# Audio tower on one core: sample loads in 16 and 15 partitions, another order of loads, ln_g and ln_b applied on the way out of the accumulator

## The chip, the core and the metric

The kernel runs on one core of a Trainium2 chip. The metric is the device time of one execution in microseconds. The core has five engines with queues of their own: TensorE (PE, with its weight loads PEld), VectorE (DVE), ScalarE (ACT), GpSimd (POOL) and SyncE (SP). SP, ACT and POOL issue transfers, which up to 16 transfer engines carry out.

## The reference

The input `x` is (256, 16000) float32. Each clip is padded by 384 zeros and cut into 32 frames of 512 samples, 8192 frames in all. What is computed, per frame of 512 channels:

```python
h = einsum('bfh,kh->bfk', frames, D)                 # D: orthonormal DCT, 512 x 512
x = layernorm(layernorm(h), ln_g, ln_b)              # (x - mu) / sqrt(var + eps) * g + b
q, k, v = x @ wq + bq, x @ wk + bk, x @ wv + bv      # 8 heads of 64
qp, kp = x @ wqp + bqp, x @ wkp + bkp                # 8 heads of 12 numbers
logits = q.k / 8 - pscale * |qp - kp|^2              # over the 32 frames of a clip
h = h + softmax(logits) @ v @ wo + bo
y = layernorm(h)
h = h + y @ W[bin of y[..., 0]]                      # one of 8 matrices of 512 x 512
```

## The kernel before

Part one goes through 16 blocks of 512 frames (16 clips), `T` = 4 tiles of 128 frames each. Part two sorts the frames by expert and runs 71 tiles of 128 frames through the expert matrices. Matrix products are done in three passes of split float32: every operand has a "high" part rounded to the faster format (written by ScalarE) and a "low" part, the rest (written by VectorE).

The order of work is written out by hand, engine by engine, with semaphores. Block 0 has a setup stretch ahead of it; blocks 0 and 1 and the last one are unrolled, the others are a loop. Within block i the engines also prepare block i + 1.

- Samples. `load_samples` (L319) on SP waits until the eight `folded` steps of every earlier block are done, then loads block a into `xs`. For each of the four clips of a tile there is one transfer to 31 partitions (`xs[32 * c:32 * c + 31, :, :]`, four rows of 2 KB each); a fifth one brings the last 128 samples of each clip to partitions 31, 63, 95, 127.
- Fold. GpSimd's `fold_tile` (L410) waits for all five transfers of a block and forms sum and difference of each frame's halves; TensorE transposes them (`transpose_frames`), ScalarE and VectorE make the high and low parts (`frames_high`, `frames_low`), `dct` multiplies, `h_out` and `h_stats` give h and its statistics, GpSimd's `z_scale` the scale, `z_tiles` z.
- z. `transpose_z` puts a quarter of z into `qk[cc % 2]`, `z_high` and `z_low` read it there and write `zt_h` and `zt_l`.
- ln_g and ln_b are folded into the weights: in the setup, wq, wk, wv and the point weights are scaled row by row as they are split, 20 small ScalarE and 20 VectorE instructions besides `wo`'s; products of `ln_b` with all five raw weights (`shift_row`, L1107, and the loop at L1136) give rows, which ScalarE copies to `v` and 14 tiny products turn into columns for the biases; `value_out` at L1161 then gives the bias that goes into `out_bias`.
- Order on SP in the setup: `small`, samples of block 0, `raw_dct`, wq, wk, wqp, wkp, wv, wo, the cleared table and the zero row, samples of block 1, the fixed rows of `q_features` and `k_features` (L350), then the blocks. ACT issues three small loads first, POOL two before and six after the first folds.
- After the setup GpSimd folds two tiles of block 1, waits for all low parts and clears four stretches of `qf` and `kf` (`rows_zero`, L457), which ScalarE's first pair of features and SP's fixed rows wait for. Then comes `prob_t`'s clearing (L462), `add_bias` of block 0 (L471, waits for the fixed rows), and the folds of tiles 2 and 3 of block 1.
- In a block TensorE does ten feature products (`features`: points and four pairs for q and k), with the transposes and the dct of the next block between them, the scores, `values`, `attend`, `project`, and the next block's `transpose_z` between these. The next block's first product waits for `z_low` of all four quarters.

Of the kernel before, what the change touches and what calls it, by code (L numbers as in the profile page):

```python
# [108 lines left out]
def audio_tower(nc, x, ln_g, ln_b, wq, bq, wk, bk, wv, bv, wqp, bqp, wkp, bkp, wo, bo, pscale, w_ffn,  # L109
# [11 lines left out]
    with ctx:  # L121
# [46 lines left out]
        out_bias = sb("out_bias", [P, C], f32, part1)  # L168

# [41 lines left out]
        with setup:  # L211
            raw_s = sb("raw_wq_wk", [P, 2, CC, C], f32, setup)
            raw_v = sb("raw_wv", [P, CC, C], f32, setup)
            raw_d = sb("raw_dct", [P, 2, 2, HALF], f32, setup)
            raw_p = sb("raw_wqp_wkp", [P, 2, CC, POINTS], f32, setup)
            sentinel = sb("sentinel", [P, TABLE // P], f32, setup)

            raw_o = sb("raw_wo", [P, CC, C], f32, setup)
            gain = sb("ln_gain", [P, CC], f32, setup)
            gain_q = sb("ln_gain_q", [P, CC], f32, setup)  # L220
            shift_c = sb("ln_shift", [P, CC], f32, setup)
            raw_bs = sb("raw_bias_scalar", [P, 2 * PAIRS], f32, setup)
            raw_bp = sb("raw_bias_points", [P, 2], f32, setup)
            raw_bv = sb("raw_bias_v", [P, CC], f32, setup)
            ps_c = sb("pscale_column", [HEADS, 1], f32, setup)
            ps_b = sb("pscale_b", [P, HEADS], f32, setup)
            neg_ps = sb("minus_pscale", [P, HEADS], f32, setup)
            bo_b = sb("bo_b", [P, C], f32, setup)
            v_bias = sb("v_bias", [P, CC], f32, setup)
            v_bias_b = sb("v_bias_b", [P, CC, P], f32, setup)  # L230
            zero_row = sb("zero_row", [1, CW], f32, setup)
# [25 lines left out]
        small_in_s, dct_in_s, w_in_s, wvo_in_s, gain_in_s, bias_in_s = (  # L257
            sem("small_in"), sem("dct_in"), sem("w_in"), sem("wvo_in"), sem("gain_in"), sem("bias_in"))
        pool_consts, consts_made, split_high, split_low = (sem("pool_consts"), sem("consts_made"),
                                                           sem("split_high"), sem("split_low"))  # L260
        gain_made, bias_step, bias_mm, vb_ready, ob_mm, bias_done = (
            sem("gain_made"), sem("bias_step"), sem("bias_mm"), sem("vb_ready"), sem("ob_mm"),
            sem("bias_done"))
        table_cleared, prob_t_zero, xs_zero = sem("table_cleared"), sem("prob_t_zero"), sem("xs_zero")
        rows_zero, fixed_src, fixed_rows = sem("rows_zero"), sem("fixed_src"), sem("fixed_rows")
        rows_mm, rows_ev = sem("rows_mm"), sem("rows_ev")
# [3 lines left out]
        z_ready, z_t, zt_high, zt_low = sem("z_ready"), sem("z_t"), sem("zt_high"), sem("zt_low")  # L270
# [31 lines left out]
        SPLITS = 2 + 5 * CC  # L302
        XD = 5 * 16
# [5 lines left out]
        bias_rows = [sc[0][0:1, :, :, :].rearrange("p t h k -> p (t h k)"),  # L309
                     sc[1][0:1, :, :, :].rearrange("p t h k -> p (t h k)"),  # L310
                     tr[1][0:1, :], tr[0][0:1, 0:2 * POINTS]]
        bias_out, value_out = ro

        @block.sync
        def _(sp):
# [3 lines left out]
            def load_samples(a, first):  # L319
# [5 lines left out]
                for c in range(CLIPS):  # L325
                    full = src[c, :, 0:(FRAMES - 1) * HOP].rearrange("t (f n) -> f t n", n=HOP)
                    sp.dma_start(xs[32 * c:32 * c + FRAMES - 1, :, :], full).then_inc(x_loaded, 16)
# [15 lines left out]
            load_samples(1, False)  # L343
# [45 lines left out]
            sp.wait_ge(z_t, CC * NBLOCK)  # L389
# [14 lines left out]
        def _(pool):  # L404
# [25 lines left out]
            for dst, src in ((raw_bv, bv), (raw_bs[:, 0:PAIRS], bq)):  # L430
                pool.dma_start(dst[:, :], src.rearrange("(c p) -> p c", p=P),
                               allow_slow_non_contiguous=True).then_inc(bias_in_s, 16)
            for t in range(T):
                fold_tile(0, t, True)
            pool.dma_start(raw_bs[:, PAIRS:2 * PAIRS], bk.rearrange("(c p) -> p c", p=P),
                           allow_slow_non_contiguous=True).then_inc(bias_in_s, 16)
            for n, src in enumerate((bqp, bkp)):
                pool.dma_start(raw_bp[0:POINTS, n:n + 1], points_by_parity(src.rearrange("(a p) -> a p", a=1)),
                               allow_slow_non_contiguous=True).then_inc(bias_in_s, 16)
            pool.dma_start(ps_b[:, :], pscale.rearrange("(a h) -> a h", a=1).to_broadcast([P, HEADS]))\  # L440
                .then_inc(bias_in_s, 16)
            pool.dma_start(bo_b[:, :], bo.rearrange("(a h) -> a h", a=1).to_broadcast([P, C]))\
                .then_inc(bias_in_s, 16)
            pool.dma_start(row_id[:, :], small_in[:, place["rows"][0]:place["rows"][1]])\
                .then_inc(bias_in_s, 16)
# [5 lines left out]
            pool.wait_ge(split_low, SPLITS)  # L451
            pool.wait_ge(rows_mm, 4)
# [6 lines left out]
            pool.wait_ge(rows_zero, 4)  # L459
            pool.wait_ge(fixed_src, 2)  # L460
            pool.wait_ge(bias_done, 2)
            pool.memset(prob_t[:, :, :, :], 0.0).then_inc(prob_t_zero, 1)  # L462

            def add_bias(a, first):
                for t in range(T):
# [3 lines left out]
                    elif t == 0:  # L469
                        pool.wait_ge(fixed_rows, 4 * 16)  # L470
# [905 lines left out]
```

## Time and profile before

| | |
|---|---|
| median of 3 timed runs | 1498.62 us (1498.21 to 1501.69) |
| span of the profiled execution | 1510.8 us (no other time of it is given) |
| TensorE busy | 1362.7 us, 90% |
| weight loads beside it | 1089.8 us, 72% |
| VectorE, ScalarE, GpSimd busy | 50%, 33%, 33% |
| mean granted TensorE clock | 0.968 of full speed |
| HBM read, written | 49.14 MB, 35.78 MB |

The page gives times of one execution; a share is a share of the span. A row of the timeline gives start, duration, engine, line, operation, output and inputs, the sizes, a count, and in brackets the idle time of the engine before the instruction and what ended it.

### The profile page before, as it was taken

What the parts mean: (1) busy time and instruction counts of PE and PEld (TensorE: products, weight loads), DVE (VectorE), ACT (ScalarE), POOL (GpSimd) and SP (SyncE); (2) the same over time, 40 slices, a digit from 0 to 9 for tenths busy, and PEclk for the clock granted to TensorE, in tenths of its full rate; (3) what the DMA queues carried; (4) which work ended last, traced back from release to release, by engine and by line L of the source; (5) the groups of instructions that cost most, each with busy time, mean ns of one, the idle gap of its engine ahead of it and who ended that gap; (6) DMA issues with size and microseconds to landing.
All of it is one profiled execution on the core that took longest, in us unless ns stands there. A gap on an engine that the chain in (4) does not pass through costs nothing. (4 is left out here: it accounts for less than half of the span.)

```text
span 1510.8 us, 29746 instructions
## 1 busy us (share of the span) xinstructions
PE 1362.7 (90%) x11154; PEld 1089.8 (72%) x11155; DVE 753.9 (50%) x1619; ACT 499.8 (33%) x810; POOL 504.9 (33%) x658
## 2 busy tenths in 40 slices
PE   0567999899999999999999999999999845999997
PEld 0346777778787878878787878878787634778876
DVE  0431627273736455463737455463736355655554
ACT  0423342434343433434343433434343330111111
POOL 0313132313324141414224141414323023566554
PEclk9978999999999999999999999999999967999999
DMA  1502111111112020202112020202102352444443
GB/s 28 163 21 42 40 37 45 33 42 39 48 33 60 20 58 23 55 35 46 44 36 60 21 58 24 56 35 46 44 20 50 83 169 77 156 149 152 157 148 103
DMA packets 48261, 96.58 MB, mean 64 GB/s; under 512 B 10262, under 2 KB 10646, under 8 KB 48226
## 3 DMA queue, kind: packets, MB, share of 16 engines
q1 hardware_dynamic: 33282, 60.27, 14.6%
q0 software_dynamic: 13872, 35.83, 7.6%
q8 instruction: 24, 0.39, 0.1%
q10 hardware_dynamic: 1072, 0.00, 0.0%
q14 instruction: 11, 0.09, 0.0%
HBM read 49.14 MB, written 35.78 MB: 56 GB/s over the span
## 5 line engine op out<-in xcount | busy, mean ns | idle before, releaser
L1082 PE MATMUL qk_out<-z_t_high,wqk_high 128*128 128x512 f32 (+1 forms) x640 | 267.1, 417 | 8.4 <-DVE z_t_low L768 7.4
L1082 PE MATMUL qk_out<-z_t_high,wqk_low 128*128 128x512 f32 (+1 forms) x640 | 256.2, 400 | 0.0
L1082 PE MATMUL qk_out<-z_t_low,wqk_high 128*128 128x512 f32 (+1 forms) x640 | 255.0, 398 | 0.0
L1082 PE MATMUL row_out<-w_ffn_halves,z_t_high 128*128 x568 | 183.7, 405 | 5.2 <-DVE z_t_low L1031 2.2
L1082 PEld LDWEIGHTS qk_out<-z_t_high,wqk_high 128*128 128x128 f32 (+1 forms) x640 | 119.6, 187 | 41.8 <-DVE z_t_low L768 13.9
L650 ACT ACTIVATE q_features<-qk_out,bias_scalar 64x512 f32<-64x512 f32 x128 | 87.5, 684 | 177.4 <-PE qk_out L1082 151.4
L1082 PEld LDWEIGHTS qk_out<-z_t_high,wqk_low 128*128 128x128 f32 (+1 forms) x640 | 118.8, 186 | 32.9
L752 DVE BATCH_NORM_STATS2 stat<-h 128x6 f32<-128x512 f32 x64 | 44.4, 694 | 192.2 <-ACT h L589 189.6
L1082 PEld LDWEIGHTS qk_out<-z_t_low,wqk_high 128*128 128x128 f32 (+1 forms) x640 | 119.9, 187 | 26.5 <-issue 0.3
L745 DVE TENSOR_TENSOR frames_t_low<-transposed,frames_t_high 128x512 fp32r<-128x512 f32 x64 | 43.9, 688 | 170.2 <-ACT frames_t_high L581 166.2
L855 DVE STREAM_TRANSPOSE prob_t<-prob 32x256 f32<-32x256 f32 x256 | 111.5, 435 | 27.6 <-POOL prob L504 24.5
L1082 PEld LDWEIGHTS row_out<-w_ffn_halves,z_t_high 128*128 128x128 f32 x568 | 102.9, 189 | 29.0 <-issue 10.1
L504 POOL TENSOR_TENSOR prob<-prob,prob_scale 128x256 f32<-128x256 f32 x64 | 39.4, 616 | 246.1 <-DVE prob_scale L844 246.1
L650 ACT ACTIVATE k_features<-qk_out,bias_scalar 64x512 f32<-64x512 f32 x128 | 87.6, 684 | 97.1 <-PE qk_out L1082 87.4
L718 ACT ACTIVATE z_t_high<-transposed 128x512 fp32r<-128x512 f32 x71 | 42.5, 598 | 212.6 <-PE transposed L1326 212.6
L1082 PE MATMUL row_out<-w_ffn_halves,z_t_low 128*128 x284 | 111.7, 393 | 0.0
L1088 PE MATMUL transposed<-small,folded_tiles 128*128 128x128 f32 x256 | 41.3, 286 | 75.3 <-POOL folded_tiles L417 75.3
L1082 PE MATMUL row_out<-wo_high,attended_t_high 128*128 128x512 f32 x256 | 108.1, 422 | 0.9 <-DVE attended_t_low L860 0.9
L1082 PE MATMUL row_out<-wv_high,z_t_high 128*128 128x512 f32 x256 | 103.5, 404 | 0.0
L1082 PE MATMUL row_out<-wo_high,attended_t_low 128*128 128x512 f32 x256 | 102.2, 399 | 0.0
L1082 PE MATMUL row_out<-wo_low,attended_t_high 128*128 128x512 f32 x256 | 102.0, 398 | 0.0
L424 POOL TENSOR_SCALAR var_eps<-mean_var 128x4 f32<-128x4 f32 x16 | 3.3, 207 | 292.8 <-DVE mean_var L755 292.8
(163 smaller groups left out, 2714.5 us busy)
## 6 DMA issues: line engine op xcount, KB each, us to landing
h_rows<-h SPq DMA_DIRECT2D x64, 257.0 KB, 3.1
samples<-in_x SPq DMA_DIRECT2D x64, 248.0 KB
w_ffn_halves<-in_L_ffn_W SPq DMA_DIRECT2D x8, 1024.0 KB, 8.7
q_features<-v SPq DMA_DIRECT2D x65, 96.0 KB
k_features<-v SPq DMA_DIRECT2D x65, 96.0 KB
gathered<-h_rows,index_now POOLq DMA_INDIRECT x71, 3.4
out<-result,index_now POOLq DMA_INDIRECT x71, 2.9
raw_wq_wk<-in_L_attn_wq SPq DMA_DIRECT2D x1, 1024.0 KB, 8.7
```

What stands on the lines that cost most here:

```text
L424: pool.tensor_scalar(var_e[:, :], mv[:, :, 1], 1.0 + EPS, EPS * EPS, ALU.mult, ALU.add)\
L504: pool.tensor_tensor(pr, pr, rc[:, t % 2, :].unsqueeze(2).to_broadcast([P, HEADS, FRAMES]), ALU.mult).then_inc(normed, 1)
L650: act.activation(f[rows, 2 * m + j, :], qk[side][rows, :], ACT.Identity, bias=bias_s[rows, side * PAIRS + m:side * PAIRS + m + 1]).then_in ...
L718: act.activation(z2t_h[:, k, :, :], tr[k][:, :], ACT.Copy).then_inc(z2t_high, 1)
L745: dve.tensor_tensor(xt_l[:, t % 2, :, :], tr[t % 2][:, :].rearrange("p (c r) -> p c r", c=4), xt_h[:, t % 2, :, :], ALU.subtract).then_inc ...
L752: dve.bn_stats(stat[:, t, :], h[:, t, :]).then_inc(stat_d, 1)
L855: last = dve.transpose(prob_t[q, t % 2, :, 32 * c:32 * c + 32], prob[q, t % 2, :, :])
L1082: last = pe.matmul(out_ap, w, m, start=n == 1, stop=n == 3 * len(pairs))
L1088: last = pe.transpose(tr[t % 2][:, c * P:(c + 1) * P], fold[:, t % 2, c // 2, (c % 2) * P:(c % 2 + 1) * P], ident)
```

## The change

In words:

- Sample loads: each 31-partition transfer becomes one of 16 and one of 15 partitions, for all blocks; nine transfers per block instead of five.
- Order: SP loads `small`, samples 0, `raw_dct`, wq, wk, wv, samples 1, wo, then the table. ACT issues pscale, ln_g, ln_b, wqp, wkp and the five bias vectors. POOL issues three loads ahead of the first folds.
- ln_g and ln_b: `z_high` is done twice, with `scale=gain` and `bias=shift_c`, once rounded to `zt_h` and once in full to `z` (a new semaphore `zg_made`); `z_low` subtracts the two in memory. This holds for all blocks. The weights are split as they are, one instruction per engine and weight; the rows of `ln_b`, their copies and their transposes are gone; 1/8 is applied as `scale` in q's `pair_features`.
- `value_bias` (TensorE) and wo's split move from the setup into block 0: `value_bias` after `transpose_frames(1, 1)`, `wo_h` on ScalarE before the first pair of features, and `project_setup` on VectorE after the first two `frames_low` of block 1.
- GpSimd's clearing of `qf` and `kf` waits for all low parts but wo's, that of `prob_t` for the last one and for `out_bias`.
- VectorE's order in the setup: dct tiles and statistics, low parts of the point weights, z, low part of wq, the four `z_low`, the small bias steps, low part of wk, `v_bias_b`, two copies of the fixed rows, low part of wv.

```diff
+                    for at, end in ((0, 16), (16, FRAMES - 1)):
+                        sp.dma_start(xs[32 * c + at:32 * c + end, :, :], full[at:end, :, :])\
+                            .then_inc(x_loaded, 16)
...
-            for n, w in enumerate((wqp, wkp)):
-                sp.dma_start(raw_p[:, n, :, :], w.rearrange("(c p) n -> p c n", p=P)).then_inc(w_in_s, 16)
-            sp.dma_start(raw_v[:, :, :], wv.rearrange("(c p) n -> p c n", p=P)).then_inc(wvo_in_s, 16)
-            sp.dma_start(raw_o[:, :, :], wo.rearrange("(c p) n -> p c n", p=P)).then_inc(wvo_in_s, 16)
+            sp.dma_start(raw_v[:, :, :], wv.rearrange("(c p) n -> p c n", p=P)).then_inc(wv_in_s, 16)
+            load_samples(1, False)
+            sp.dma_start(raw_o[:, :, :], wo.rearrange("(c p) n -> p c n", p=P)).then_inc(wo_in_s, 16)
...
-            load_samples(1, False)
...
-            pool.wait_ge(split_low, SPLITS)
-            pool.wait_ge(rows_mm, 4)
+            pool.wait_ge(split_low, SPLITS - 1)
+            pool.wait_ge(fixed_src, 2)
+            pool.wait_ge(ps_mm, 1)
+            pool.wait_ge(vb_ready, 1)
...
+            pool.wait_ge(split_low, SPLITS)
+            pool.wait_ge(bias_done, 1)
...
-                act.activation(zt_h[:, cc, :], qk[cc % 2][:, :], ACT.Copy).then_inc(zt_high, 1)
+                act.activation(zt_h[:, cc, :], qk[cc % 2][:, :], ACT.Identity, scale=gain[:, cc:cc + 1],
+                               bias=shift_c[:, cc:cc + 1]).then_inc(zt_high, 1)
+                act.activation(z_affine(cc), qk[cc % 2][:, :].rearrange("p (t r) -> p t r", t=T), ACT.Identity,
+                               scale=gain[:, cc:cc + 1], bias=shift_c[:, cc:cc + 1]).then_inc(zg_made, 1)
...
+            act.wait_ge(wp_in_s, 2 * 16)
+            for n in range(2):
+                act.activation(wqk_h[:, n, :, C:QK].rearrange("a c (two p h) -> a c two p h", two=2, p=POINT),
+                               raw_p[:, n, :, :].rearrange("a c (h two p) -> a c two p h", two=2, p=POINT),
+                               ACT.Copy).then_inc(split_high, 1)
+            act.wait_ge(gain_in_s, 2 * 16)
+            act.wait_ge(w_in_s, 2 * 16)
+            act.activation(wqk_h[:, 0, :, 0:C], raw_s[:, 0, :, :], ACT.Copy).then_inc(split_high, 1)
+            z_high(0, 0, True)
+            z_high(0, 1, True)
+            act.activation(wqk_h[:, 1, :, 0:C], raw_s[:, 1, :, :], ACT.Copy).then_inc(split_high, 1)
+            z_high(0, 2, True)
+            z_high(0, 3, True)
+            act.wait_ge(wv_in_s, 16)
+            act.activation(wv_h[:, :, :], raw_v[:, :, :], ACT.Copy).then_inc(split_high, 1)
...
-                dve.tensor_tensor(zt_l[:, cc, :], qk[cc % 2][:, :], zt_h[:, cc, :], ALU.subtract)\
+                dve.wait_ge(zg_made, a * CC + cc + 1)
+                dve.tensor_tensor(zt_l[:, cc, :].rearrange("p (t r) -> p t r", t=T), z_affine(cc),
+                                  zt_h[:, cc, :].rearrange("p (t r) -> p t r", t=T), ALU.subtract)\
...
+            def project_setup():
+                dve.wait_ge(ob_mm, 1)
+                dve.tensor_tensor(out_bias[:, :], bo_b[:, :], value_out, ALU.add).then_inc(bias_done, 1)
+                dve.wait_ge(split_high, SPLITS)
+                dve.tensor_tensor(wo_l[:, :, :], raw_o[:, :, :], wo_h[:, :, :], ALU.subtract).then_inc(split_low, 1)
...
+            def value_bias():
+                pe.wait_ge(vb_ready, 1)
+                pe.wait_ge(wo_in_s, 16)
                 for cc in range(CC):
+                    last = pe.matmul(value_out, v_bias_b[:, cc, :], raw_o[:, cc, :],
+                                     start=cc == 0, stop=cc == CC - 1)
+                last.then_inc(ob_mm, 1)
```

## Rows read from the trace of the kernel before

**Rows 1.** SP's timeline: first point copy of blocks 1, 2, 9 and 10.
```profile
193.56 0.85 SPq L361 DMA_DIRECT2D q_features<-v  x1
...
269.15 0.84 SPq L361 DMA_DIRECT2D q_features<-v  x1
...
753.87 0.83 SPq L361 DMA_DIRECT2D q_features<-v  x1
...
821.91 0.84 SPq L361 DMA_DIRECT2D q_features<-v  x1
```

**Rows 2.** Stage table: length, PE, PEld, DVE, ACT, POOL busy, PEclk, DMA, GB/s.
```profile
8.00:36.00 28.00, 0.00 (x0) 0.00 (x0) 0.00 (x0) 0.00 (x0) 0.00 (x0) 1.00 0.07 25
40.00:48.00 8.00, 0.00 (x0) 0.00 (x0) 0.00 (x0) 0.00 (x0) 0.00 (x0) 1.00 0.89 304
...
720.00:745.00 25.00, 25.00 (x223) 20.06 (x222) 20.41 (x48) 8.27 (x16) 3.93 (x8) 1.00 0.11 43
```

**Rows 3.** Timeline of all engines, 50 to 57 us: the first work.
```profile
50.98 0.72 POOL L416 TENSOR_TENSOR folded_tiles<-samples 128x256 f32<-128x256 f32 x1 [47.46 <-DMA samples<-in_x]
...
52.11 1.06 ACT L575 ACTIVATE dct_high<-raw_dct 128x1024 fp32r<-128x1024 f32 x1 [48.34 <-DMA raw_dct<-const_dct]
...
53.20 1.64 DVE L740 TENSOR_TENSOR dct_low<-raw_dct,dct_high 128x1024 fp32r<-128x1024 f32 x1 [49.34 <-ACT dct_high L575]
...
56.18 0.55 PE L1082 MATMUL row_out<-dct_high,frames_t_high 128*128 128x256 f32 x1 [1.26 <-DVE frames_t_low L745]
```

**Rows 4.** Timeline of all engines, 86 to 133 us: the end of the setup.
```profile
86.15 1.22 DVE L818 COPY h_plus_bias<-minus_pscale 12x2048 f32<-12x2048 f32 x1
...
108.26 0.73 POOL L416 TENSOR_TENSOR folded_tiles<-samples 128x256 f32<-128x256 f32 x1 [33.83 <-DMA samples<-in_x]
...
111.11 3.65 POOL L457 MEMSET q_features<- 32x2048 f32 x2
...
126.21 4.92 POOL L471 TENSOR_TENSOR h_plus_bias<-h,out_bias 128x512 f32<-128x512 f32 x4 [5.87 <-DMA k_features<-h_plus_bias]
...
132.54 1.11 PE L1088 MATMUL transposed<-small,folded_tiles 128*128 128x128 f32 x4 [9.48 <-POOL folded_tiles L417]
```

**Rows 5.** SP's timeline, 0 to 60 us; the duration is that of the issue.
```profile
3.03 22.82 SPq L327 DMA_DIRECT2D samples<-in_x  x4
...
37.93 0.59 SPq L333 DMA_DIRECT2D raw_dct<-const_dct  x1
...
57.78 30.96 SPq L327 DMA_DIRECT2D samples<-in_x  x4
```

**Rows 6.** Transfers by tile: count, size, us from issue to landing.
```profile
small<-const_small SPq DMA_DIRECT2D x1, 250.0 KB, 2.9
```

**Rows 7.** Timeline, 62 to 91 us: a bias row, a low part, the first features.
```profile
62.83 3.59 PE L1115 MATMUL scores<-raw_wq_wk,ln_shift 128*1 128x512 f32 x8
...
78.95 2.28 DVE L796 TENSOR_TENSOR wo_low<-raw_wo,wo_high 128x2048 fp32r<-128x2048 f32 x1
...
90.58 0.80 PE L1082 MATMUL qk_out<-z_t_high,wqk_high 128*96 128x512 f32 x1
```

**Rows 8.** Timeline of ScalarE and VectorE where block 8 meets block 9.
```profile
744.15 0.60 ACT L597 ACTIVATE z_t_high<-qk_out 128x512 fp32r<-128x512 f32 x1 [2.82 <-PE qk_out L1105]
...
745.96 0.68 DVE L768 TENSOR_TENSOR z_t_low<-qk_out,z_t_high 128x512 fp32r<-128x512 f32 x1
...
749.76 0.77 ACT L632 ACTIVATE v<-qk_out,bias_query_points,two_pscale 96x512 f32<-96x512 f32 x1 [5.01 <-PE qk_out L1082]
```

**Rows 9.** TensorE's timeline after an idle stretch that ended at 109.82.
```profile
112.41 0.63 PE L1082 MATMUL qk_out<-z_t_low,wqk_high 128*128 128x512 f32 x1
...
112.84 0.63 PE L1082 MATMUL qk_out<-z_t_high,wqk_low 128*128 128x512 f32 x1
...
116.13 0.40 PE L1082 MATMUL qk_out<-z_t_low,wqk_high 128*128 128x512 f32 x1
```

**Rows 10.** Timeline of TensorE in block 1: the first scores.
```profile
210.76 0.75 PE L1192 MATMUL scores<-k_features,q_features 128*32 128x32 f32 x64 [3.09 <-DMA k_features<-v]
```

More of the change, by code:

```diff
@@ L168, in audio_tower @@
         out_bias = sb("out_bias", [P, C], f32, part1)
+        gain = sb("ln_gain", [P, CC], f32, part1)
+        shift_c = sb("ln_shift", [P, CC], f32, part1)
         exceeds = out_bias[:, 0:EXPERTS * NTILE].rearrange("p (e t) -> p e t", e=EXPERTS)
@@ L474, in scatter_ids @@
             def scatter_ids(i, first):
+                if first:
+                    pool.wait_ge(row_id_in_s, 16)
                 if not first:
@@ L650, in pair_features @@
                     act.activation(f[rows, 2 * m + j, :], qk[side][rows, :], ACT.Identity,
-                                   bias=bias_s[rows, side * PAIRS + m:side * PAIRS + m + 1]).then_inc(ev, 1)
+                                   scale=HD ** -0.5 if side == 0 else 1.0, bias=bias_s[rows, side * PAIRS + m:side * PAIRS + m + 1]).then_inc(ev, 1)
             def exponent(i, t):
@@ L666, in body @@
                     frames_high(i + 1, 0, False)
+                if first:
+                    act.wait_ge(wo_in_s, 16)
+                    act.activation(wo_h[:, :, :], raw_o[:, :, :], ACT.Copy).then_inc(split_high, 1)
                 pair_features(i, 0, 0)
@@ L789, in _ @@
-            z_tiles(0, True)
-            for cc in range(CC):
-                dve.wait_ge(split_high, 1 + 4 * CC + cc + 1)
-                dve.scalar_tensor_tensor(out=wv_l[:, cc, :], in0=raw_v[:, cc, :], scalar=gain[:, cc:cc + 1],
-                                         in1=wv_h[:, cc, :], op0=ALU.mult, op1=ALU.subtract)\
-                    .then_inc(split_low, 1)
-            dve.wait_ge(split_high, SPLITS)
-            dve.tensor_tensor(wo_l[:, :, :], raw_o[:, :, :], wo_h[:, :, :], ALU.subtract).then_inc(split_low, 1)
+            for n in range(2):
+                dve.wait_ge(split_high, 2 + n)
+                low, high = [w[:, n, :, C:QK].rearrange("a c (two p h) -> a c two p h", two=2, p=POINT)
+                             for w in (wqk_l, wqk_h)]
+                dve.tensor_tensor(low, raw_p[:, n, :, :].rearrange("a c (h two p) -> a c two p h", two=2, p=POINT),
+                                  high, ALU.subtract).then_inc(split_low, 1)
@@ L926, in body @@
                     frames_low(i + 1, 1)
+                    if first:
+                        project_setup()
                     for t in range(2, T):
@@ L1106, in transpose_z @@
                 last.then_inc(z_t, 1)
-            def shift_row(n):
-                if n == 0:
-                    pe.wait_ge(w_in_s, 4 * 16)
-                    pe.wait_ge(gain_in_s, 3 * 16)
-                w = (raw_s[:, 0], raw_s[:, 1], raw_v)[n]
-                for cc in range(CC):
-                    last = pe.matmul(bias_rows[n], shift_c[:, cc:cc + 1], w[:, cc, :],
-                                     start=cc == 0, stop=cc == CC - 1)
-                last.then_inc(rows_mm, 1)
             pe.wait_ge(small_in_s, 16)
+            pe.wait_ge(bias_in_s, 16)
+            pe.matmul(ps_out, const("head_of")[0:HEADS, :], ps_c[:, :], start=True, stop=True).then_inc(ps_mm, 1)
             transpose_frames(0, 0)
@@ L1185, in scores @@
                         pe.wait_ge(fixed_rows, 4 * 16)
+                        pe.wait_ge(bias_step, 1)
+                        pe.wait_ge(bias_done, 1)
                     else:
@@ L1198, in values @@
                     pe.wait_ge(v_ev, i * T + t - 1)
+                elif isinstance(i, int) and i == 0:
+                    pe.wait_ge(split_low, 6)
                 product(ro[t % 2][:, :],
@@ L1257, in body @@
                             transpose_frames(i + 1, 1)
+                            if first:
+                                value_bias()
                         if n == 3:
```

189 lines of the change are left out of this document (64 added, 125 removed).

## The prediction

> **What bounds the kernel now.** I read the stage table first, then the engines' timelines from 0 to 135 us with what ended their idle times, then one block boundary in the steady part.
>
> The kernel has three stretches: a start, fifteen further blocks of 68.0 us each (753.87 to 821.91, [rows 1]), and the expert stage. From 140 us on TensorE is nearly always busy (25.00 of 25.00 us in 720:745, [rows 2]), so only the start, or something added to a block's chain, can move the end. The start is not bound by work. GpSimd waits 81.3 us for `samples`: 47.46 of them to 50.98 [rows 3] and 33.83 to 108.26 [rows 4]. The stage table says why. In 8:36 nothing but the sample load runs, and the transfer engines are busy to 0.07 at 25 GB/s; in 40:48, with the weights in flight, they are busy to 0.89 at 304 GB/s [rows 2]. 0.07 of 16 engines is one engine: each of the four 31-partition loads runs on a single one, and 1 MB at 25 GB/s is 40 us. The second load, issued from 57.78 [rows 5], needs its 50 us to 108.26 in the same way.
>
> **Part 1, sample loads in 16 and 15 partitions.** Instead of four 31-partition loads and the tails SP issues nine transfers. A spread transfer took SP 0.59 us to issue (`raw_dct`) or 0.84 (a point copy) [rows 1, 5]; SP took 22.82 us over the four old ones, held up by the full queue [rows 5]. I take 0.55, so the ninth leaves at 3.0 + 9 x 0.55 = 8.0. The 250 KB `small` landed 2.9 us after its issue [rows 6], so the first fold starts at about 11.0 instead of 50.98. Bounds: 9.0 if the issue is quicker, 14 with 0.84 each and some queueing; 50.98 if nothing spreads.
>
> The Trainium skill ("DMA: Bandwidth & Descriptors", section on why a DMA increments its semaphore by 16) says a transfer is split over the largest number up to 16 that divides the outermost dimension: 31 gives 1, 16 and 15 give 16 and 15. The 0.07 agrees for 31; nothing in this trace has 16 or 15 partitions. The same page's "Rules for kernel authors" speaks against the change: splitting a transfer into partition halves is not worth it, since halves share the same engines. By that rule nothing would be gained, the 1498 of rival C; with one engine busy of sixteen the first rule has the trace behind it.
>
> **Part 2, the order of loads.** `raw_dct` now leaves SP at 8.0 behind 1.4 MB of samples and point weights; at 304 GB/s [rows 2] it is in at about 12. Its two halves take 1.06 us on ScalarE and 1.64 on VectorE [rows 3], then the first frames' low part follows, so the first dct matmul is at D = 16, where it was at 56.18 [rows 3]. All that follows on SP up to the second sample load is 4 MB more, 13 us at 304 GB/s, in by 30 even if it starts late. The second sample load waits for the first folds (about 18) and lands by 31; GpSimd wants it at D + 15.5 = 31.5 and TensorE only at D + 31, so a late landing hides. ScalarE gives up some 6 us for ten small issues at its start, where it waits anyway.
>
> **Part 3, one split per weight, no bias rows.** Removed between D and the first feature product: forty one-column products with `ln_shift` (eight took 3.59 us, [rows 7]), their copies and transposes, and sixteen small scaled splits on each of ScalarE and VectorE. These stood between the dct tiles. Without them the four dct tiles end at D + 10.4 (two at the low clock, 2.9 us each with transposes, two at the high one, and the wait for each low part), the statistics at D + 12, the scale at D + 13.7, the point weights' splits beside it, z at D + 15.9 and its first transposes at D + 17. Then VectorE does wq's low part in one instruction (2.28 us for 2048 columns, as `wo_low`, [rows 7]), and the z_low quartet waits for ScalarE, which does two passes per tile and wk's split between: the last is done at D + 23.7. The first feature product starts there, at 39.7; before it stood at 90.58 [rows 7], 34.4 us after the first dct. Bounds of this stretch: 18 and 34.4.
>
> **Part 4, what is late next.** The four q/k products alone would let TensorE go on, but the pad memsets and the fixed rows form a chain through VectorE, GpSimd and SP. VectorE from D + 23.7: the small bias steps 0.7, wk's low part 2.28, `v_bias_b` 0.4, two fixed-row copies of 1.22 [rows 4], wv's low part 2.28, ending at D + 31.8. GpSimd waits for it (`split_low` 6), then four memsets, 3.65 us a pair [rows 4], to D + 39.1. SP then issues the fixed rows; from the memsets' end (111.11 + 2 x 3.65 and two short steps: 118.46) to their landing at 126.21 it took 7.75 us [rows 4], so D + 46.9. Beside it TensorE does four products of 12 matmuls (2.8 us each at the high clock), the first two frame transposes, `value_bias` (4 to 5.6 us) and a dct, to D + 43: hidden. `project_setup` ends at D + 44.9 and `prob_t`'s memset at D + 46.7, just hidden too; later than D + 46.9 each microsecond counts. add_bias takes 4.92, one fold 1.46 (two of 0.73) [rows 4], and the transposes of tile 2 start at D + 53.3 = 69.3. Before they started at 132.54 [rows 4]. From there the order of work is the old one.
>
> Gain at that point: 132.54 - 69.3 = 63.2 us, of which 40.2 comes by D and the rest because the second sample load no longer holds the folds to 108.26.
>
> **Part 5, what is added to every block.** Each z tile gets a second ScalarE pass, and with scale and bias one costs 0.77 rather than 0.60 [rows 8]: 4 x 0.94 = 3.8 us per block on an engine busy to a third. The place that matters is the boundary: z_high of the last tile ended at 744.75, z_low began at 745.96 [rows 8], held by VectorE's own queue (statistics and channel of an h1 tile); the second pass would end at 745.7. The cover is 1.2 us, the need 0.95; the fifteen boundaries have 1.2 to 4.1, this one the least. Cost 0; without the cover 0.95 x 15 = 14 us. z_low now reads memory instead of the accumulator: 0.57 (a quarter of `wo_low`) for 0.68, at best 1.5 us over all blocks; taken as 0. SP's nine issues per block, some 7 us, replace 40 us of held-up ones; the queue has nothing urgent behind them. The scale in the q features rides in an instruction that exists.
>
> **Sum.** Against the profiled execution: span 1510.8 - 63 = 1448. No time other than the span is given for it, and it is 12 us above the median of the timed runs; I take the gain off the median: 1498.6 - 63 = 1436.
>
> **Rivals.**
> A. TensorE stays at the low clock and takes the chain's place. The trace shows 0.63 us for a 512-column matmul, one every 0.43, after an idle stretch (112.41 to 112.84), and 0.40 later [rows 9]. After the change TensorE is thinly used from D + 10 to D + 23.7. If all of its work up to the transposes of tile 2 ran low: five products at 5.1, `value_bias` 5.6, a dct 2.6, transposes 2.2, from D + 23.7 to D + 59.6: 6.3 us more. With later weights or sample landings 6 to 13 us: 1442 to 1449. Against: low stretches in the trace end after 3.5 to 10 us of work.
> B. More is gained: two early blocks are longer than 68.0; the second ran 193.56 to 269.15 = 75.6 [rows 1]. In it TensorE waited 3.09 us for a point copy [rows 10] while samples were in flight. If the one-engine queue is what holds such copies, the early blocks shrink to 68: up to 7.6 and some 6.6 in the next, 14 us, hence 1422 to 1430. Against: the profiled execution is 12 us above the timed runs, so the timed ones may not have those waits.
> C. It doesn't spread: the halves run on one engine too. Then the second load lands at 108 as before, the memsets wait for the folds as before, and everything gained sooner is waited away: 1498.
> D. Slower: spread loads collide with the point copies just ahead of them in SP's queue, in every block. Price: the 3.09 us of [rows 10] and 1.7 us of low clock after it, times 14, is 67 us, 4 more than the gain: 1503. It decides where a block's point copies land later than 14 us after the first one's issue at nearly every block. Against: copies and samples share SP's queue in order, the copies first, and the samples then use 3 to 6 us instead of 40.
>
> **Numbers.** The forecast 0.60, A 0.16, B 0.18, C 0.03, D 0.03. The first has its own range, 1431 to 1441, as its terms (first fold, D, the setup stretch) may each be off by 2 to 5 us. 8 in 10 needs most of A and half of B: 1425 to 1450. About 0.3% (4.5 us) can be told from no change. Faster by more: 0.94; within: 0.03, C; slower: 0.03, D.
>
> **What would show it.** First fold at 9 to 14 and DMA share well over 0.07 from 4 to 30 us; first dct near 16; first feature product near 40, transposes of tile 2 near 69; fixed rows the last release of add_bias; blocks of 68 us; the boundary's z_low still held by VectorE. Wrong if folds still start near 50, if blocks are longer than 68.5, or if GpSimd at add_bias waits for `bias_done` or for samples.

## The result, and the profile after

Before: 1499.46 us (1498.21 to 1501.69). After: 1437.05 us (1436.47 to 1438.91). The ratio is 0.9589, 95% interval 0.9575 to 0.9603; the forecast was 1436. A second set of runs (e12 below) gave 1440.05 against 1501.62: 0.9597, interval 0.9579 to 0.9614. The sum came out right; two of its parts did not, and it is luck that they cancelled.

First the stage table of after (length, then PE, PEld, DVE, ACT and POOL busy, PEclk, DMA share, GB/s), which answers to [rows 2].

```profile
3.00:10.00 7.00, 0.48 (x2) 0.39 (x2) 0.45 (x6) 1.28 (x1) 0.61 (x2) 1.00 0.86 136
10.00:20.00 10.00, 0.91 (x4) 0.71 (x4) 0.26 (x1) 1.06 (x1) 2.37 (x4) 1.00 1.10 222
20.00:30.00 10.00, 8.54 (x51) 7.80 (x51) 5.78 (x10) 4.14 (x7) 4.13 (x5) 1.00 1.04 302
8.00:36.00 28.00, 10.86 (x64) 9.71 (x64) 9.72 (x16) 9.96 (x13) 9.16 (x11) 1.00 1.05 254
40.00:48.00 8.00, 3.13 (x13) 1.98 (x11) 3.71 (x5) 7.86 (x10) 0.00 (x0) 0.50 0.00 0
...
720.00:745.00 25.00, 24.77 (x161) 19.68 (x160) 21.08 (x49) 10.54 (x18) 5.39 (x10) 1.00 0.05 21
```

The loads spread: from 8 to 36 us the transfer engines are busy all the time at 254 GB/s, where one of them moved 25 GB/s. But samples move slowly. The first line is mixed with the small transfers that ScalarE issues, and the third with the second sample load; two stretches with one kind alone show it better. The first is from e11 below (the kernel before with the split and nothing else), where only samples move, the second from after, where only weights do:

```profile
5.00:9.00 4.00, 0.00 (x0) 0.00 (x0) 0.00 (x0) 0.00 (x0) 0.00 (x0) 1.00 1.05 133
...
20.00:24.00 4.00, 3.09 (x13) 2.52 (x13) 2.78 (x3) 1.19 (x2) 4.00 (x5) 1.00 1.04 385
```

At the same busy share, samples go at 133 GB/s and weights at 385. SP's timeline answers to [rows 5], the duration being that of the issue:

```profile
3.03 5.73 SPq L326 DMA_DIRECT2D samples<-in_x  x8
8.81 0.70 SPq L329 DMA_DIRECT2D samples<-in_x  x1
9.55 0.43 SPq L333 DMA_DIRECT2D raw_dct<-const_dct  x1
...
24.16 3.51 SPq L326 DMA_DIRECT2D samples<-in_x  x8
```

GpSimd's timeline of the whole setup answers to the first row of [rows 3] and to [rows 4]:

```profile
17.63 0.72 POOL L414 TENSOR_TENSOR folded_tiles<-samples 128x256 f32<-128x256 f32 x1 [14.02 <-DMA samples<-in_x]
...
55.88 3.67 POOL L449 MEMSET q_features<- 32x2048 f32 x2 [17.23 <-DVE wv_low L820]
59.60 3.65 POOL L449 MEMSET k_features<- 32x2048 f32 x2
68.94 1.81 POOL L453 MEMSET prob_t<- 128x2048 f32 x1 [5.69 <-DMA k_features<-h_plus_bias]
71.12 4.92 POOL L463 TENSOR_TENSOR h_plus_bias<-h,out_bias 128x512 f32<-128x512 f32 x4 [0.38 <-issue]
76.00 0.72 POOL L414 TENSOR_TENSOR folded_tiles<-samples 128x256 f32<-128x256 f32 x1
```

The folds are 33 us earlier, and no fold waits for the second load any more. What holds tile 2 is now a wait of 17.23 us for VectorE's `wv_low`. TensorE's rows at which it had been idle over 0.5 us answer to [rows 3, 4 and 7]:

```profile
22.23 0.55 PE L1087 MATMUL row_out<-dct_high,frames_t_high 128*128 128x256 f32 x1 [0.66 <-DVE frames_t_low L749]
...
38.99 1.97 PE L1111 MATMUL qk_out<-small,z 128*128 128x128 f32 x8 [7.58 <-DVE z L768]
...
48.34 0.71 PE L1087 MATMUL qk_out<-z_t_high,wqk_high 128*96 128x512 f32 x1 [4.18 <-DVE z_t_low L774]
...
77.46 1.12 PE L1093 MATMUL transposed<-small,folded_tiles 128*128 128x128 f32 x4 [7.08 <-POOL folded_tiles L415]
```

Last, ScalarE and VectorE where a block meets the next, at the place of [rows 8]:

```profile
741.58 0.78 ACT L600 ACTIVATE z_t_high<-qk_out,ln_shift,ln_gain 128x512 fp32r<-128x512 f32 x1 [2.52 <-PE qk_out L1111]
742.25 0.77 ACT L602 ACTIVATE z<-qk_out,ln_shift,ln_gain 128x512 f32<-128x512 f32 x1
```

```profile
743.66 0.24 DVE L885 TENSOR_SCALAR channel<-h 128x1 f32<-128x1 f32 x1
743.82 0.68 DVE L774 TENSOR_TENSOR z_t_low<-z,z_t_high 128x512 fp32r<-128x512 f32 x1
```

The second pass ends at 743.02 and `z_t_low` starts at 743.82 with no wait, straight behind the channel of an h1 tile: 0.8 us of cover is left, and here the pass costs nothing. Over the fifteen boundaries between blocks the cover left is 0.26 to 0.97 us.

Block by block, from the first feature product of one to that of the next, in profiled executions (us; "block 0-1" is from that of block 0 to that of block 1):

```
                            tile 2   block 0-1  1-2    2-3    3-4    span
before                      132.54   95.81      74.18  75.98  69.02  1510.8
before again (e0)           131.91   97.78      73.17  72.52  68.74  1500.1
after                        77.46   82.23      70.55  68.26  67.90  1434.7
e12, after again             77.44   82.38      71.66  67.89  67.77  1434.8
e1, the split alone          70.95   67.67      67.97  67.92  67.86  1424.2
e11, the split alone again   71.54   67.66      67.86  67.91  67.77  1424.6
e3, split of two loads       77.37   83.50      71.54  72.99  69.37  1442.6
```

"Tile 2" is the start of the transposes that the forecast put at 69.3. Against e0, whose span is near the timed median, after gains 65.4: 54.4 up to tile 2, 7.7 in blocks 1 to 3, some 3 in the rest.

### The profile page after: what moved, and what is told of

Read it like the earlier page. It is cut to its first block and busy times, and to the rows that moved or that the text cites. A ratio compares the mean times of both kernels' runs of the same rounds, so it can differ in the third digit from the quotient of the medians.

```text
span 1434.7 us, 29879 instructions
## 1 busy us (share of the span) xinstructions
PE 1338.6 (93%) x11086; PEld 1078.5 (75%) x11087; DVE 754.2 (53%) x1600; ACT 547.4 (38%) x855; POOL 515.8 (36%) x653
## 5 line engine op out<-in xcount | busy, mean ns | idle before, releaser
L1087 PEld LDWEIGHTS qk_out<-z_t_low,wqk_high 128*128 128x128 f32 (+1 forms) x640 | 118.9, 186 | 26.1 <-issue 0.2
L1087 PE MATMUL row_out<-wv_high,z_t_low 128*128 128x512 f32 x256 | 100.1, 391 | 0.0
```

Source lines behind the costliest of these rows:

```text
L1087: last = pe.matmul(out_ap, w, m, start=n == 1, stop=n == 3 * len(pairs))
```

## The experiments

### The parts alone

**e1_split_only**: the kernel before, with

```diff
-        XD = 5 * 16
+        XD = 9 * 16
...
-                    sp.dma_start(xs[32 * c:32 * c + FRAMES - 1, :, :], full).then_inc(x_loaded, 16)
+                    for at, end in ((0, 16), (16, FRAMES - 1)):
+                        sp.dma_start(xs[32 * c + at:32 * c + end, :, :], full[at:end, :, :])\
+                            .then_inc(x_loaded, 16)
```

> The kernel before with one edit: every 31-partition sample load becomes one of 16 and one of 15 partitions. Theory 1 (the gain is the one transfer engine that carried the samples, the rest of the change is worth little or nothing): first fold near 12 to 15, first dct near 20, first feature product 34 us later near 54, the transposes of tile 2 near 70 to 74, total 1428 to 1440, as the whole change or better. Theory 2 (the shorter setup is worth its 8 to 10 us as well, as the prediction's stretch of 34.4 against 23.7 us says): total 1443 to 1450.

Measured: 1426.91 us, ratio 0.9513 (0.9486 to 0.954), 10 us faster than the whole change.

**e2_whole_loads**: the changed kernel with these lines put back to one load of 31 partitions.

> The changed kernel with the sample loads put back to 31 partitions. Theory 1: everything gained sooner is waited away at the second sample load, which lands near 108; total within 5 us of the kernel before, 1494 to 1503. Theory 2: the shorter setup shows by itself, total 1485 to 1492.

Measured: 1499.23 us, ratio 0.9987 (0.9972 to 1.0001), tile 2 at 131.83. Without the split the rest of the change is worth nothing.

**e3_split_first_two**: the changed kernel, split only where `a < 2`.

> The changed kernel, where only the loads of blocks 0 and 1 are split; from block 2 on they are single 31-partition loads. The transposes of tile 2 came at 77.5 after the change, 55 us sooner than before, and the total is 62 us lower, so some 7 us come from later. Theory B (one-engine loads in flight held up block 1 and 2): the start as in the changed kernel, blocks 1 and 2 again 3 to 7 us longer each, total 1441 to 1450. Rival (those blocks' length has another reason, or the profiled run of before was odd): total 1436 to 1439.

Measured: 1444.32 us, ratio 0.9627 (0.9604 to 0.965): spread loads from block 2 on are worth 7.3 us. Rows of VectorE and TensorE in e3 at two boundaries show where:

```profile
273.79 0.69 DVE L876 TENSOR_TENSOR h<-h_plus_bias,row_out 128x512 f32<-128x512 f32 x1 [3.52 <-DMA h_rows<-h]
...
343.16 0.69 DVE L876 TENSOR_TENSOR h<-h_plus_bias,row_out 128x512 f32<-128x512 f32 x1 [2.90 <-DMA h_rows<-h]
```

```profile
276.30 0.47 PE L1088 MATMUL qk_out<-z_t_high,wqk_high 128*96 128x512 f32 x1 [2.32 <-DVE z_t_low L775]
...
345.67 0.47 PE L1088 MATMUL qk_out<-z_t_high,wqk_high 128*96 128x512 f32 x1 [1.72 <-DVE z_t_low L775]
```

The largest of these waits stands one boundary earlier:

```profile
200.79 0.69 DVE L876 TENSOR_TENSOR h<-h_plus_bias,row_out 128x512 f32<-128x512 f32 x1 [4.91 <-issue]
```

```profile
203.31 0.74 PE L1088 MATMUL qk_out<-z_t_high,wqk_high 128*96 128x512 f32 x1 [3.63 <-DVE z_t_low L775]
```

With the sample load on one engine, the h1 stores land late (6.7 us after the issue at 194.0, where e12's at 196.6 took 3.2), VectorE waits for their buffer, and `z_t_low` behind it in VectorE's queue holds the next block's features. That is rival B's loss, in e3 by the stores rather than by the point copies that the rival named. In the kernel before both are there: TensorE waits 3.09 us for a point copy in block 1 (1.93 in e0) and 2.64 us for `z_t_low` at the end of it (1.96 in e0); after the change neither wait is left in blocks 1 to 3.

**e0_before_again**: the kernel before, unaltered, one run.

> The kernel before, unchanged, for a second trace of it: the one at hand spans 1510.8, 12 us more than its timed runs. If its early blocks were odd, the second trace has a span near 1497 and blocks 1 to 3 nearer to 68 us; if they are always so long, they are 74 to 76 us again and the excess is elsewhere.

Measured: 1501.85 us, span 1500.1, blocks 1 and 2 again 73.2 and 72.5: the long early blocks belong to the kernel, not to the one profiled execution, whose span was 10.7 longer.

### The start of the changed kernel

Beside e4, e5, e6 and e8 the kernel before took 1512.13 us, 12 us more than in the first set, so their ratios are compared and not their times with those above.

**e4_prob_late**: the clearing of `prob_t` moved.

```diff
-            pool.wait_ge(split_low, SPLITS)
-            pool.wait_ge(bias_done, 1)
-            pool.memset(prob_t[:, :, :, :], 0.0).then_inc(prob_t_zero, 1)
...
+                if first:
+                    pool.wait_ge(split_low, SPLITS)
+                    pool.memset(prob_t[:, :, :, :], 0.0).then_inc(prob_t_zero, 1)
```

> The changed kernel with one move: GpSimd clears prob_t (1.81 us) behind the folds of block 1's second half of tiles instead of ahead of the first of them, where in the changed kernel it starts at 68.94, as wo_low ends, and delays add_bias of tile 2 to 71.12. Theory 1 (this clearing lies on the path from the first fixed rows to TensorE's transposes of tile 2, which come at 77.46): add_bias starts at about 69.2, the transposes at 75.5, the total falls by 1.9 to 2.2 us, to 1435. Rival (VectorE or the loads end that wait anyway, or the gain is lost in a later gap of block 1): within 0.5 us of the changed kernel's 1437.

Measured: 1451.00 us, ratio 0.9595 (0.9579 to 0.9612), no gain. GpSimd in e4:

```profile
71.08 4.92 POOL L460 TENSOR_TENSOR h_plus_bias<-h,out_bias 128x512 f32<-128x512 f32 x4 [7.90 <-DMA k_features<-h_plus_bias]
```

The clearing was just hidden, as predicted; the fixed rows' landing is what add_bias waits for. Theory 1 of this run was wrong, my forecast's chain right.

**e5_loads**: point weights and bias vectors moved from ScalarE's queue to SP's.

```diff
             sp.dma_start(raw_d[:, :, :, :], dct_in).then_inc(dct_in_s, 16)
+            for n, w in enumerate((wqp, wkp)):
+                sp.dma_start(raw_p[:, n, :, :], w.rearrange("(c p) n -> p c n", p=P)).then_inc(wp_in_s, 16)
...
             sp.dma_start(raw_v[:, :, :], wv.rearrange("(c p) n -> p c n", p=P)).then_inc(wv_in_s, 16)
+            for n, src in enumerate((bqp, bkp)):
+                sp.dma_start(bias_p[0:POINTS, n:n + 1], points_by_parity(src.rearrange("(a p) -> a p", a=1)),
...
+            for dst, src in ((bias_s[:, 0:PAIRS], bq), (bias_s[:, PAIRS:2 * PAIRS], bk), (v_bias[:, :], bv)):
+                sp.dma_start(dst, src.rearrange("(c p) -> p c", p=P),
```

> The changed kernel with its point weights wqp and wkp and its five bias vectors issued by SyncE's queue, the point weights behind dct, the vectors behind wv, instead of by ScalarE's queue at the start, where they share the first 12 us with the sample loads. Theory 1 (those small packets are what delays the first fold from 13.6, where it is with the split alone, to 17.6): the first fold comes at 13.6 to 14.5, the first dct matmul at 18 to 19, the setup's chain moves up by 3 to 4 us as far as ScalarE's and VectorE's weight splits follow, the total falls to 1433 or 1434. Rival (wk or wv end the chain of weight splits, so that GpSimd's clearings still begin at 55.9): the first feature comes 3 to 4 us earlier but the transposes of tile 2 stay at 77.5, total within 0.7 us of 1437.

Measured: 1445.34 us, ratio 0.9557 (0.9537 to 0.9578), beside e4's 0.9595: 5.7 us by the medians, 2.8 by the two spans (1443.5 for 1446.3), tile 2 at 72.21 for 77.42. SP and GpSimd in e5:

```profile
3.04 3.52 SPq L326 DMA_DIRECT2D samples<-in_x  x8
```

```profile
14.15 0.72 POOL L422 TENSOR_TENSOR folded_tiles<-samples 128x256 f32<-128x256 f32 x1 [10.53 <-DMA samples<-in_x]
```

So 3.5 us of the late first fold were made by the small transfers that ScalarE issues beside the samples; without them SP's eight issues take 3.52 us instead of 5.73. e5 moves the point weights (rows of 384 bytes) and the bias vectors (four-byte elements) together, so it does not show which of the two costs more.

**e6_order**: on ScalarE the splits of wk and wv ahead of `z_high`, on VectorE the fixed-row copies first and `wv_low` early.

```diff
+            dve.wait_ge(spread_in_s, 2 * 16)
+            dve.tensor_scalar(neg_ps[:, :], ps_b[:, :], -1.0, None, ALU.mult).then_inc(bias_step, 1)
+            for parity, dst in enumerate((v, hb)):
+                dve.tensor_copy(dst[FIXED:FIXED + POINT, :, :],
...
             z_low(0, 0)
+            scalar_low(1)
...
+            dve.wait_ge(split_high, 6)
+            dve.tensor_tensor(wv_l[:, :, :], raw_v[:, :, :], wv_h[:, :, :], ALU.subtract).then_inc(split_low, 1)
```

> The changed kernel with another order on two engines in the setup: ScalarE splits the high parts of wk and wv ahead of z_high, VectorE copies the point scales and the fixed rows at its start, takes wk_low behind the first z_low and wv_low right behind the last. GpSimd's clearings wait for wv_low in the changed kernel, which ends at 55.77 after 4.2 us of v_bias_b and fixed-row copies. Theory 1 (GpSimd's late start in clearing, by VectorE's order, sets when tile 2 can be folded): clearing starts 4 to 5 us earlier, at about 51, the transposes of tile 2 at 73, and the total is 1432 to 1433, though the first feature comes 2 to 4 us later than at 48.3. Rival (the features, not the clearings, set the time once the first comes later): the total stays within 1 us of 1437 or rises by up to 3.

Measured: 1448.80 us, ratio 0.9592 (0.9568 to 0.9617), no gain, and by my own edit: the copies at the front of VectorE's queue ran 1.71 and 1.75 us and put the first frames' low part, with the first dct (26.30 for 22.23), 4 us back; clearing started at 53.83, 2 us earlier, and tile 2 at 76.47, 1 us earlier. Features coming later did not set it: TensorE still waits 4.15 us for GpSimd's fold before tile 2.

**e8_every_other**: each load to every other partition.

```diff
-                    for at, end in ((0, 16), (16, FRAMES - 1)):
-                        sp.dma_start(xs[32 * c + at:32 * c + end, :, :], full[at:end, :, :])\
+                    for at in range(2):
+                        sp.dma_start(xs[32 * c + at:32 * c + FRAMES - 1:2, :, :], full[at:FRAMES - 1:2, :, :])\
```

> The changed kernel with each sample load going to every other partition of its chunk (16 even ones, 15 odd ones) instead of to 16 and 15 adjacent ones: same bytes, packets and count of loads. In the changed kernel a sample packet of 2 KB takes about 190 ns with all engines busy, a weight packet of 2 KB to 128 partitions about 88 ns. Theory 1 (the slow packets come from 16 neighbouring partitions being written at once): packets fall towards 100 to 130 ns, the first fold comes 2 to 4 us earlier than 17.6, the total falls by 2 to 4 us. Rival (they are slow by the way the samples lie in memory or for another reason that both forms share): packets near 190 ns, first fold at 17.6, total within 0.5 us of 1437.

Measured: 1457.73 us, ratio 0.9644 (0.9619 to 0.967), slower than e4 by 6.7 us. From the packet records: between 3 and 13 us the median 2 KB sample packet took 98 ns for after's 149, but the mean, which the 190 ns of the expectation is, fell only from 196 to 159, and the fold came only 0.5 us earlier (17.10). Theory 1 is not borne out. The loss stands in blocks 1 and 2, 76.84 and 75.74 us long for e4's 74.85 and 68.84, where TensorE has gaps of 5.78, 1.77 and 3.44 us of the kind treated next. In block 1 the median packet fell from 244 to 160 ns and the mean rose from 254 to 390, with packets of up to 5.8 us; SP took 7.40 us for eight issues, where after took 3.97. The partitions need not be the reason for that: in e11, which loads adjacent partitions, the same packets have a median of 84 ns, a mean of 320 and a longest of 4.8 us, and TensorE has no gap.

### Gaps in the first blocks

Every kernel with the change and all loads split has one to three gaps of TensorE over 1 us in blocks 1 and 2 that end on no semaphore (`issue` in the rows). The kernel before has one as well, 3.87 us at 295.71 (1.75 in e0), e2 has two and e3 one; e1 and e11 have none. This is after's, in TensorE's timeline:

```profile
151.79 0.77 PE L1169 MATMUL scores<-k_features,q_features 128*32 128x32 f32 x64
...
160.12 0.63 PE L1169 MATMUL scores<-k_features,q_features 128*32 128x32 f32 x48
163.42 0.33 PE L1169 MATMUL scores<-k_features,q_features 128*32 128x32 f32 x16 [2.67 <-issue]
```

It falls inside a run of 32 matmuls that has no wait in it, and in six kernels ahead of the same instruction: 971 matmuls stand before it in after, e12, e4, e5, e6 and e8. Transfers of kind "instruction", 16 KB each, are recorded only up to 254 us and again from 1086, that is, while TensorE meets code for the first time and not while it repeats the loop. In four of the six (after, e12, e6, e4) the one before the gap took 2.60, 2.81, 3.13 and 3.54 us, and the gap was 2.67, 3.49, 3.84 and 4.10; in e5 (gap 4.67) and e8 (5.78) no such slow one is recorded ahead of it. In e3 the slowest of all, 3.95 us from 154.18, has no gap behind it: TensorE's next one over 0.6 us is the wait for `z_t_low` at 203.31. The Trainium skill ("Runtime: NRT & Kernel Launch", "Instruction fetch mechanics") has code fetched in 16 KiB blocks ahead of need and the cost mostly hidden; the block size agrees, and whether these gaps are code that was not hidden is not shown by any run here.

**e10_load_after_scores**: one wait added on SP.

```diff
                 if load:
+                    sp.wait_ge(scored, PAIRS * (i + 1))
                     load_samples(i + 2, False)
```

> The changed kernel with one wait added on SyncE: the sample load of each block is issued when the block's scores are done (about 175 us in block 1) instead of right behind the point copies (144.57). Theory 1 (in the blocks whose code is met for the first time, TensorE waits in the scores for its next 16 KB of instructions, whose packet stands behind sample packets that take 3 to 6 us on the same DMA engine): the gap of 2.7 us or more at 163 goes, block 1 to 2 shrinks to 68, the instruction packets near the scores take about 1 us, and the total falls by 2.5 to 4.5 us against the changed kernel. Rival 1 (the gap is the point copies' late landing or something else at that place): the gap stays, total within 0.5 us. Rival 2 (the load now stands in the way of the stores of h1 and of the next point copies, or comes too late for the folds at 204): later blocks grow above 67.9 us each, total up by some us.

Measured: 1442.33 us, ratio 0.9596 (0.9578 to 0.9615); e12 beside it 0.9597. The gap left its place and two others came. Ahead of the first one in e10, TensorE's row and the stage table:

```profile
158.99 0.54 PE L1094 MATMUL transposed<-small,folded_tiles 128*128 128x128 f32 x2 [2.96 <-issue]
```

```profile
152.00:156.00 4.00, 4.00 (x80) 3.10 (x78) 0.88 (x2) 0.81 (x2) 0.00 (x0) 1.00 0.06 4
156.00:159.00 3.00, 0.04 (x2) 0.01 (x1) 0.00 (x0) 0.00 (x0) 0.00 (x0) 1.00 0.00 0
```

Between 152 and 159 one transfer is recorded in all, the 16 KB of code from 153.2, and it took 3.63 us with nothing beside it. So a slow code transfer needs no sample packets beside it, and theory 1 falls: the gaps stayed, and so did the total. That the gap is TensorE waiting for code fits these rows, but the four pairs above are a correlation, and e3, e5 and e8 do not follow it. The cause of the gaps stays open.

**e12_after_again** and **e11_split_again**: the changed kernel and e1 once more, on one chip.

> The changed kernel once more, unaltered, beside the three others, because the chip of the last four runs showed before at 1512 where the first showed 1499. All theories: ratio 0.959 to 0.960 to before. What is looked at is TensorE's gap in the scores of block 1, 2.67 us at 163.42 in the first trace of the changed kernel and 3.8 to 5.8 us in the last four runs: the theory of late code says that its size goes with how late the 16 KB instruction packet next to it lands (2.60 us against 2.67, 3.13 against 3.84, 3.54 against 4.10 so far).

> The kernel before with the sample loads in 16 and 15 partitions and nothing else, once more, on the same chip as the changed kernel. Theory 1 (the rest of the change costs about 10 us beside the split, by a later start of tile 2 and by gaps in the first blocks): 0.951 to 0.953, 9 to 12 us below the changed kernel run beside it, no gap of TensorE over 1 us between 75 and 420 us. Rival (the 10 us were a difference between two chips or two calls): within 3 us of the changed kernel.

Measured: 1440.05 us, 0.9597; and 1426.41 us, 0.9502 (0.9485 to 0.9518). The split alone is 13.6 us faster than the whole change by the medians, 10.2 by the two spans.

**e7_together**: e5's and e10's edits, and `wv_low` ahead of `v_bias_b` and the copies.

```diff
             scalar_low(1)
+            dve.wait_ge(split_high, 6)
+            dve.tensor_tensor(wv_l[:, :, :], raw_v[:, :, :], wv_h[:, :, :], ALU.subtract).then_inc(split_low, 1)
             dve.tensor_copy(v_bias_b[:, :, :], ...)
```

> The changed kernel with three edits: point weights and bias vectors issued by SyncE behind dct and behind wv (measured alone: 4.8 us less), wv_low taken on VectorE ahead of v_bias_b and the two copies of the fixed rows (GpSimd's clearings then begin some 2.8 us earlier), and the sample loads issued behind the scores. Theory 1: the parts add up: 4.8 + 2.8 + 2.5 to 4.5, so 10 to 12 us less than the changed kernel, ratio 0.951 to 0.953, level with the split alone. Rival (the features of block 0 are now what ends the wait for tile 2, since TensorE is busy until about 65 us with them): the clearing's 2.8 us bring under 1 us, ratio 0.954 to 0.955.

Measured: 1437.28 us, 0.9573 (0.956 to 0.9587), 2.8 us less than e12 and not 10 to 12; tile 2 at 72.35 for e5's 72.21. The swap brought nothing, since GpSimd's clearing waits for all three, `wv_low`, `v_bias_b` and the copies: it began at 50.79 where e5's began at 50.67. The features had no part in it, so the rival's reason was wrong as well. The head start was not kept either: the first features of block 1 come 5.1 us earlier than in e12, and blocks 1 to 3 then take 6.8 us longer (214.1 for 207.3), with gaps of 2.99 and 3.03 us. No version tried beats the split alone.

### Why the split alone is faster

GpSimd in e11, the split alone:

```profile
13.29 0.72 POOL L418 TENSOR_TENSOR folded_tiles<-samples 128x256 f32<-128x256 f32 x1 [9.77 <-DMA samples<-in_x]
...
43.90 3.65 POOL L459 MEMSET q_features<- 32x2048 f32 x2 [4.19 <-DVE wo_low L798]
47.60 3.82 POOL L459 MEMSET k_features<- 32x2048 f32 x2
...
61.27 5.04 POOL L473 TENSOR_TENSOR h_plus_bias<-h,out_bias 128x512 f32<-128x512 f32 x4 [3.52 <-DMA k_features<-h_plus_bias]
66.27 0.73 POOL L418 TENSOR_TENSOR folded_tiles<-samples 128x256 f32<-128x256 f32 x1
```

And TensorE in e11, at the first feature product and at tile 2:

```profile
55.24 0.47 PE L1084 MATMUL qk_out<-z_t_high,wqk_high 128*96 128x512 f32 x1 [0.40 <-DVE z_t_low L770]
...
71.54 0.60 PE L1090 MATMUL transposed<-small,folded_tiles 128*128 128x128 f32 x4
```

In e11 GpSimd's clearing begins at 43.90, in after at 55.88, because in e11 every weight is split before the first feature product (55.24), in after some behind it (48.34). Of these 12.0 us, 4.3 are the earlier first dct (17.92 in e11 for 22.23), the other 7.7 the order of work behind it. The first fold of tile 2 comes 9.7 us earlier (66.27 for 76.00), the transposes only 5.9, because in e11 TensorE is still busy with features until 71.54. After's features come 6.9 us sooner and run out of work: TensorE stands 7.08 us before tile 2 (6.90 in e12). Its granted clock in e12 is 1.00 in 60:73, falls to 0.50, the lower level, behind that idle time (74:80), and is 1.00 again in 81:90. e11 has no gap over 0.6 us from its first feature product to 1090 us, and 1.00 from 60 to 90 us. In the two spans: 5.9 us to tile 2, 1.9 more to the end of block 0, 3.8 in block 1 (the gap of 3.49), 1.5 over blocks 3 to 14, and 2.9 back behind the last block: 10.2 in all. That the 1.9 are the lower clock is argued from these rows, and the cause of the 3.8 is open; no run takes the parts of the rest one by one, beyond the loads (e5) and two orders (e6, e7).

## Why the forecast was right, step by step

The mechanism was right: one transfer engine carried the samples, e2 without the split gains nothing, and e1 with the split alone gains 73 us. The closeness of 1437 to 1436 is luck: 8 us too much were credited to the start, and 7.7 us came from blocks 1 to 3, which the forecast had left out. D is again the start of the first dct matmul.

**First fold, 11.0, measured 17.63, out of its bounds (9 to 14).** The nine issues ended at 9.51 for 8.0, and the landing took 8.1 us behind them for 2.9. I took the landing from `small`, 250 KB with the engines free, and not 1 MB over its rate. 3.5 us go with ScalarE's small transfers (e5); the other 3 fit samples moving at 133 GB/s where I had 304 in mind, which is worked out and not tested. The Trainium skill ("DMA: Bandwidth & Descriptors", section on why a DMA increments its semaphore by 16) splits a load over the largest number up to 16 that divides its outermost dimension, and e1 and e2 agree: with 31 partitions the busy share is 0.09 in 8:36 (e2), with 16 and 15 it is 1.07 in 5:10 (e1). The same page's rule that halves are not worth splitting ("Rules for kernel authors") gives as its reason that both halves run on the same 16 engines. Here the whole ran on one, the reason does not hold, and the split gains 73 us in e1 (1500.26 to 1426.91).

**From D on, predicted and measured.** D itself was 22.23 for 16: `raw_dct`, put at 12, kept ScalarE waiting until 18.65. First feature D + 26.1 for 23.7; `wv_low` ends at D + 33.5 for 31.8; clearing ends at D + 41.0 for 39.1; add_bias starts at D + 48.9 for 46.9; tile 2 at D + 55.2 for 53.3. One term was off, the stretch from the first z transposes to the last `z_t_low` (9.2 us for 6.7), and it stayed to the end. ScalarE fills that stretch: from 40.14 to 47.40 it does the eight passes of `z_high` and wk's split without a wait. The chain through VectorE, GpSimd and SP is the one that I named, e4 included. The gain at this point is 54.4 to 55.1, for 63.2.

**Part 5, nothing per block.** Right to within 0.13 us a block: [rows 8]'s place keeps 0.8 us of cover, and over blocks 4 to 14 a block takes 67.95 us in e12 and 67.82 in e11. `z_t_low` did not get shorter by reading memory: 0.68 us, as before.

**Rival B, given 0.18, for up to 14 us.** It came in part and paid for the missed 8: 7.7 us in blocks 1 to 3 against e0, and e3, in which the loads from block 2 on are on one engine again, loses 7.3. After still has its gap of 2.67 us there, and before one of 3.87, which are not rival B's. I had left it out of the forecast since the profile of before ran 12 us above the median; e0 shows that the long blocks are there in a span of 1500.1 too.

**Rival A** did not carry it: TensorE is at the low clock in 40:48 (PEclk 0.50 there), but what it does there is hidden, since ScalarE is busy for 7.86 of these 8 us, and tile 2 waits for GpSimd. **C and D** did not happen; point copies at [rows 1]'s places stand 68.09 apart (751.73 and 819.82).

**What the sum missed.** I credited the new order and the single splits with 34.4 - 23.7 us up to the first feature. On the path to tile 2 they are worth less than nothing (77.46 for e11's 71.54), since what counts there is when clearing can begin, and I did not work out what the split alone would do to that. Most of the gain up to tile 2 that the sum credits to the change as a whole is the split's.

## What to carry to other kernels

Before crediting a part that brings some product forward, follow the other chains that meet it later: here features came 7 us sooner and the clearing behind them 12 us later. Time a load by its bytes over a rate that was seen for its own shape, and count whatever shares the engines with it, small transfers from other queues too. Where two parts are changed at once, work out each one alone, since the sum hides which of them pays.

## What the hardware showed that I had not expected

Sample loads to 16 and 15 adjacent partitions moved at 133 GB/s with the transfer engines busy to 1.05 (e11, 5:9), weights to 128 partitions at 385 with 1.04 (after, 20:24). Whether the number of partitions or the layout of `x` makes the difference was not tested; going to every other partition (e8) took the median packet at the start from 149 to 98 ns and the mean from 196 to 159. TensorE stood 2.7 to 5.8 us inside a run of matmuls that has no wait in it, in six kernels ahead of the same instruction, always in blocks whose code it executes for the first time; e1 and e11 run without such a gap, and its cause is open.
